# Expert rows fetched by the attention that follows the mixture stage

### Which function is being tuned?

```
x = x + 0.5 * ffn0(norm(x))        # stage a: experts choose their tokens
x = x + attention0(norm(x))        # stage b: causal, 16 heads of 16
x = x + 0.5 * ffn0(norm(x))        # stage c
x = x + 0.5 * ffn1(norm(x))        # stage d: mixture
xn = norm(x); x = x + xn + attention1(xn)   # stage e: 16 heads of 64, no mask
x = x + 0.5 * ffn1(norm(x))        # stage f: mixture, weights of stage d

# ffn1: 16 experts of inner width 128; each token goes to 4 of them
weights, indices = gate(x)                      # 4 scores and 4 experts a token
a = silu(h1) * h3                               # per expert
y = sum over the 4 experts of (a @ w2) * weight
z = silu(x @ ws1) * (x @ ws3) @ ws2             # shared expert, every token
ffn1 = y + z
```

### What was edited?

Stage `d` is called with `here = 1`: only its first group is collected there. For the other seven, `collect` stops after adding the shared expert, SP stores that, and SP also stores `back` and `coef` to a new DRAM tensor `picks`. `attention1` gets `o_rows` and `picks`. Its SP loads the picks of the next batch ahead of `xs`; its POOL, no longer a loop but written out for 7 batches, fetches the 16 tiles of rows in pairs 2 to 4 into two buffers (`take`, and `y`, whose content has been stored by then); its DVE adds them to `xs` in two to four instructions a step at (3, 0) to (4, 1), and the statistics, moments, roots and the normalisation move to (4, 2) up to (5, 3). Stage `f` collects all groups itself. In both mixture stages `factors()` is cut in four pieces, put between the first two groups' steps. At the beginning of the attention ACT splits two weights before the first transposes' copies, PE's transposes no longer wait for a weight, and POOL subtracts two of the four weights (`wl_pool`). The semaphores and two small tiles that this needs, and a smaller packing of small tiles, are left out below.

```diff
-def moe(nc, tag, x_in, x_out, xn_rows, o_rows, gate_w, w1, w3, w2, const):
+def moe(nc, tag, x_in, x_out, xn_rows, o_rows, picks, here, gate_w, w1, w3, w2, const):
...
                         again(g)
             for g in range(2, 4):
                 again(g)
+            if here < NG:
+                sp.wait_ge(factored, 1)
+                sp.dma_start(picks[0], back[:].rearrange("p t k -> p (t k)").bitcast(F32)).then_inc(picks_out, 16)
+                sp.dma_start(picks[1], coef[:].rearrange("p t k -> p (t k)")).then_inc(picks_out, 16)
             for g in range(NG):
                 if g + 4 < NG:
                     again(g + 4)
-                sp.wait_ge(used, g + 1)
+                if g < here:
+                    sp.wait_ge(used, g + 1)
+                else:
+                    sp.wait_ge(zo_used, g + 1)
                 sp.dma_start(ov[:, g * GT:(g + 1) * GT], xr[:, g % 2]).then_inc(out_stored[g % 2], 16)
                 if g + 2 < NG:
                     residual(g + 2)
             for part in range(2):
                 sp.wait_ge(out_stored[part], 16 * (NG // 2))
...
-            for t in range(NT):
+            for t in range(here * GT):
                 if t >= TAKE and t % GT == 0:
                     gp.wait_ge(used, (t - TAKE) // GT + 1)
                 for k in range(TOPK):
...
-            def factors():
-                st.link(dve.tensor_tensor_scan(flat(order), flat(keep), flat(q), 0.0, ALU.mult, ALU.add))
-                for k in range(TOPK):
-                    st.link(dve.scalar_tensor_tensor(each, order, float(TOPK - k), q, ALU.is_equal, ALU.mult))
-                    st.link(dve.scalar_tensor_tensor(each, each, 0.5, sc, ALU.mult, ALU.mult))
-                    st.link(dve.tensor_reduce(coef[:, :, k], each, AX.X, ALU.add))
+            def factor(k):
+                if k == 0:
+                    st.link(dve.tensor_tensor_scan(flat(order), flat(keep), flat(q), 0.0, ALU.mult, ALU.add))
+                st.link(dve.scalar_tensor_tensor(each, order, float(TOPK - k), q, ALU.is_equal, ALU.mult))
+                st.link(dve.scalar_tensor_tensor(each, each, 0.5, sc, ALU.mult, ALU.mult))
+                last = dve.tensor_reduce(coef[:, :, k], each, AX.X, ALU.add)
+                if k == TOPK - 1:
+                    last.then_inc(factored, 1)
+                else:
+                    st.link(last)
...
                 last.then_inc(zo_used, 1)
+                if g >= here:
+                    return
                 dve.wait_ge(zo_used, g + 1)
+                if g == 0:
+                    dve.wait_ge(factored, 1)
                 for k in range(TOPK):
                     for t in range(GT):
                         n = g * GT + t
...
-            factors()
             for g in range(NG):
                 z_mult(g, 0)
                 if g + 1 < NG:
                     split(g + 1, 0, zx_hi, pa, zx_lo)
                 z_low(g, 0)
+                if g < 2:
+                    factor(2 * g)
                 z_mult(g, 1)
                 if g + 1 < NG:
                     split(g + 1, 1, zx_hi, pa, zx_lo)
                 z_low(g, 1)
+                if g < 2:
+                    factor(2 * g + 1)
                 if g:
                     collect(g - 1)
             collect(NG - 1)
...
-def attention1(nc, tag, x_in, x_out, wq, wk, wv, wo, const):
+def attention1(nc, tag, x_in, x_out, o_rows, picks, wq, wk, wv, wo, const):
...
+        taken_rows = (take, y)
...
                     sp.wait_ge(sum_ready, b + 1)
+                    of_next = slice((b + 1) * GT * TOPK, (b + 2) * GT * TOPK)
+                    sp.dma_start(row[:].bitcast(F32), picks[0, :, of_next]).then_inc(picks_in, 16)
+                    sp.dma_start(coef[:], picks[1, :, of_next]).then_inc(picks_in, 16)
                     sp.dma_start(xs[:], xv[b + 1]).then_inc(xs_in, 16)
...
-            pe.wait_ge(wl_done, 1)
             for k in range(KC):
                 turn_x(k, f"x{k}", None, 0)
+            pe.wait_ge(wl_done, 1)
             project("q", 0, "q", None)
+            pe.wait_ge(wl_pool, 1)
+            project("k", 0, "k", None)
             pe.wait_ge(wl_done, 2)
-            project("k", 0, "k", None)
-            pe.wait_ge(wl_done, 3)
             for t in range(2):
                 project_v(0, t, f"v{t}", None)
-            pe.wait_ge(wl_done, 4)
+            pe.wait_ge(wl_pool, 2)
...
+            split_w(0)
+            split_w(1)
+            for k in range(KC):
+                job("x", k, 0, number(f"x{k}", None), 0)
+            split_w(2)
+            job("q", None, 0, number("q", None), 0)
+            split_w(3)
+            job("k", None, 0, number("k", None), 0)
+            for t in range(2):
+                job("v", (0, t), 0, number(f"v{t}", None), 0)
             for s in range(2):
...
-            def batch(b, first):
+            def fetch(k, b, first):
+
+                if k == 0:
+                    gp.wait_ge(picks_in, b * 32 + 32)
+                if k == 1 and not first:
+                    gp.wait_ge(stored, b * 16)
+                for t in range(GT):
+                    if k >= 2 and t % 2 == 0:
+                        gp.wait_ge(added, b * 2 * TOPK + ((k - 2) * 2 + t // 2 + 1))
+                    gp.indirect_dma_start(out=taken_rows[k % 2][:, t], out_offset=None, in_=o_rows,
+                                          in_offset=bass.IndirectOffsetOnAxis(ap=row[:, t * TOPK + k:t * TOPK + k + 1], axis=0)).then_inc(
+                                              taken[k % 2][t // 2], 16)
+
+            def batch(b, first, last_one):
                 for pr in range(PAIRS):
                     if pr == 2:
                         if not first:
                             gp.wait_ge(m_done, number("o1", b) + 1)
                         gp.wait_ge(xn_ready, b + 1)
                         gp.tensor_tensor(x_sum[:], xs[:], xn[:], ALU.add).then_inc(sum_ready, 1)
+                        if not last_one:
+                            fetch(0, b, first)
+                    if pr == 3 and not last_one:
+                        fetch(1, b, first)
+                        fetch(2, b, first)
+                    if pr == 4 and not last_one:
+                        fetch(3, b, first)
                     widen(b * PAIRS + pr, pr % 2)
 
-            batch(0, True)
-            with gp.Fori(1, BATCH) as b:
-                batch(b, False)
+            for n in (1, 3):
+                gp.wait_ge(wh_done, n + 1)
+                gp.tensor_tensor(w_lo[n][:], raw[:, n], w_hi[n][:].bitcast(F32), ALU.subtract).then_inc(wl_pool, 1)
+            batch(0, True, False)
+            for b in range(1, BATCH):
+                batch(b, False, b == BATCH - 1)
...
+            def add_rows(k, half_n, b):
+
+                if (k, half_n) == (0, 0):
+                    dve.wait_ge(xs_in, b * 16 + 32)
+                    dve.wait_ge(picks_in, b * 32 + 32)
+                if k:
+                    dve.wait_ge(added, b * 2 * TOPK + ((k - 1) * 2 + half_n + 1))
+                dve.wait_ge(taken[k % 2][half_n], b * 64 + (k // 2 + 1) * 32)
+                for t in range(half_n * 2, half_n * 2 + 2):
+                    n = t * TOPK + k
+                    last = dve.scalar_tensor_tensor(xs[:, t], taken_rows[k % 2][:, t], coef[:, n:n + 1], xs[:, t], ALU.mult, ALU.add)
+                last.then_inc(added, 1)
+
...
-            def next_norm(pr, s, batch):
-                if (pr, s) == (3, 2):
-                    tile_stats(batch)
-                if (pr, s) == (3, 3):
+            def next_norm(pr, s, b):
+                for part in {(3, 0): ((0, 0),), (3, 1): ((0, 1),), (3, 2): ((1, 0), (1, 1)), (3, 3): ((2, 0), (2, 1)),
+                             (4, 0): ((3, 0),), (4, 1): ((3, 1),)}.get((pr, s), ()):
+                    add_rows(*part, b)
+                if (pr, s) == (4, 2):
+                    dve.wait_ge(added, b * 2 * TOPK + 2 * TOPK)
+                    tile_stats()
+                if (pr, s) == (4, 3):
                     moments()
-                if (pr, s) == (4, 0):
+                if (pr, s) == (5, 0):
                     first_root()
                     better_root()
-                if (pr, s) == (4, 2):
+                if (pr, s) == (5, 1):
                     better_root()
                     better_root()
-                if (pr, s) == (4, 3):
+                if (pr, s) == (5, 2):
                     normalise(0, 2)
-                if (pr, s) == (5, 2):
+                if (pr, s) == (5, 3):
                     normalise(2, GT)
...
+            dve.wait_ge(wh_done, 1)
+            lo(w_lo[0][:], raw[:, 0], w_hi[0][:], wl_done)
+            for k in range(KC):
+                job("x", k, 0, 0, 0)
+            dve.wait_ge(wh_done, 3)
+            lo(w_lo[2][:], raw[:, 2], w_hi[2][:], wl_done)
+            job("q", None, 0, 0, 0)
+            job("k", None, 0, 0, 0)
...
```

(51 more changed lines are left out.)

7 lines of the change are left out of this document (4 added, 3 removed).

### What did one profiled run look like?

How to read it: one execution, slowest core, us unless ns; L and a number is a source line. 1 busy time by engine, 2 the same in 40 slices (tenths; PEclk the granted TensorE clock), 3 DMA queues, 4 the chain that set the end, 5 groups by cost and what they waited for, 6 DMA issues and landing times. The chain is left out here.

```text
span 4335.7 us, 71235 instructions
## 1 busy us (share of the span) xinstructions
PE 3418.2 (79%) x23668; PEld 2591.1 (60%) x23669; DVE 2393.8 (55%) x4826; ACT 2002.7 (46%) x4064; POOL 1191.0 (27%) x1028
## 2 busy tenths in 40 slices
PE   4599949988996399953994359999999999549843
PEld 4499935555555299942983235666566666339833
DVE  4644346666563644447554356655665565575634
ACT  1566614444451466644441136555655565444410
POOL 2244311221112144432645500000000000226455
PEclk6699969999995599975997679999999999769966
DMA  3343220000003234252553310000000000415533
GB/s 120 96 106 83 33 57 6 26 16 21 16 21 123 81 86 90 52 129 68 167 168 120 117 59 1 11 11 11 2 11 11 7 6 6 147 55 170 165 115 118
DMA packets 206714, 293.61 MB, mean 68 GB/s; under 512 B 30944, under 2 KB 167904, under 8 KB 206176
## 3 DMA queue, kind: packets, MB, share of 16 engines
q1 hardware_dynamic: 153440, 176.07, 12.2%
q0 software_dynamic: 52992, 113.82, 11.2%
HBM read 193.09 MB, written 96.73 MB: 67 GB/s over the span
## 5 line engine op out<-in xcount | busy, mean ns | idle before, releaser
L2408 ACT ACTIVATE e_prob<-e_s_ps,e_small 128x512 f32<-128x512 f32 x512 | 346.7, 684 | 172.0 <-PE e_t_ps L2298 87.1
L2519 DVE TENSOR_REDUCE e_small<-e_s_ps 128x2 f32<-128x1024 f32 x256 | 313.3, 1224 | 170.6 <-PE e_s_ps L2285 166.6
L2497 POOL TENSOR_TENSOR e_wide<-e_small,const 128x512 f32<-128x512 f32 x64 | 66.6, 1041 | 1024.0 <-DVE e_small L2592 1024.0
L1825 ACT ACTIVATE b_pt<-b_t_ps 128x1024 f32<-128x1024 f32 (+3 forms) x256 | 180.9, 706 | 306.9 <-PE b_t_ps L1757 305.9
L2319 PE MATMUL e_z_ps<-e_pt,e_v 128*64 128x512 f32 x1024 | 275.5, 617 | 0.4 <-DVE e_zf L2599 0.4
L2298 PE MATMUL e_t_ps<-const,e_prob 128*128 128x128 f32 x2048 | 268.8, 274 | 8.5 <-ACT e_pt L2397 5.3
L2298 PEld LDWEIGHTS e_t_ps<-const,e_prob 128*128 128x128 f32 x2048 | 234.6, 141 | 54.4 <-issue 20.2
L2008 DVE TENSOR_REDUCE b_small<-b_s_ps 128x2 f32<-128x1024 f32 (+3 forms) x256 | 209.7, 819 | 82.7 <-PE b_s_ps L1736 78.7
L2525 DVE COPY e_pt<-e_t_ps 128x512 f32<-128x512 f32 x256 | 175.4, 685 | 71.6 <-PE e_t_ps L2298 67.9
L692 DVE TENSOR_TENSOR ae_h_lo<-ae_hid,ae_h_hi 128x512 fp32r<-128x512 f32 x128 | 88.7, 693 | 205.9 <-ACT ae_h_hi L639 182.4
L692 DVE TENSOR_TENSOR ce_h_lo<-ce_hid,ce_h_hi 128x512 fp32r<-128x512 f32 x128 | 88.7, 693 | 206.0 <-ACT ce_h_hi L639 182.8
(11 more groups left out here) (741 smaller groups left out, 11252.4 us busy)
## 6 DMA issues: line engine op xcount, KB each, us to landing
o_rows_dram<-d_big SPq DMA_DIRECT2D x36, 512.0 KB
o_rows_dram<-f_big SPq DMA_DIRECT2D x36, 512.0 KB
ae_raw<-w_dram SPq DMA_DIRECT2D x16, 1024.0 KB
ce_raw<-w_dram SPq DMA_DIRECT2D x16, 1024.0 KB
d_big<-x_dram SPq DMA_DIRECT2D x16, 512.0 KB, 8.7
f_big<-x_dram SPq DMA_DIRECT2D x16, 512.0 KB, 9.2
d_raw<-m_dram SPq DMA_DIRECT2D x54, 128.0 KB, 3.5
f_raw<-m_dram SPq DMA_DIRECT2D x54, 128.0 KB, 3.4
```

The source lines that it names most:

```text
L1825: act.activation(pt[:, kt % 2, a, :, 0:width], t_ps[:, :, 0:width], ACT.Exp).then_inc(p_ready, 1)
L2408: act.activation(prob[:, at], s_ps[:, at], ACT.Exp, bias=nmx[:, at:at + 1], accum_out=sums[:, buf, h * QT + s:h * QT + s + 1]).then_inc(p_ ...
L2519: dve.tensor_reduce(nmx[:, at:at + 2], s_ps[:, at:at + 2], AX.X, ALU.max, negate=True).then_inc(mx_ready, 1)
```

### How long did it take before?

| What | us |
|---|---|
| median of 3 runs (lowest, highest) | 4349.98 (4341.11, 4354.35) |
| the profiled execution | 4337.88 |
| its span, first to last instruction | 4335.7 |
| PE busy in the span | 3418.2 (79%) |
| DVE busy | 2393.8 (55%) |
| ACT busy | 2002.7 (46%) |
| POOL busy | 1191.0 (27%) |

### What happened to the run time?

New time over old: 0.9742, so faster.

The changed kernel takes **4239.23 us** (median of 4 runs, 4237.00 to 4245.11), the kernel before beside it 4352.16 (4341.11 to 4361.45): ratio 0.9742, 95% interval 0.9722 to 0.9761, 113 us less. I had said 4248 (4222 to 4294). The profiled execution takes 4239.63 us with a span of 4237.8, so the spans differ by 97.9 us.

| Stretch | before | after | difference | predicted |
|---|---|---|---|---|
| start to the first gather of `d`'s tail | 2274.09 | 2278.95 | +4.9 | 0 |
| tail of `d`, to attention's first load | 235.38 | 128.47 | -106.9 | -105.3 |
| to the first scores | 44.64 | 29.86 | -14.8 | -12.3 |
| to the first maximum in the steps of batch 7 | 1008.55 | 1019.48 | +10.9 | +11 |
| to the first gather of `f`'s tail | 543.69 | 547.19 | +3.5 | 0 |

The account below looks back on a forecast made before the run. PE bounds the attention loop; `d`'s tail waits in a loop of gather trains, late releases and adds. Terms -105.3 - 12.3 + 11 + 4.3 = -102.3 give 4235.6 us profiled, 4248 at the median, range 4222 to 4294.

Parts of the forecast that it names:

- The late release: Tail of `d`: PE's release of group 0, 21.25 us late, goes; first collect 21.25 us earlier, at 2301.97.
- the factors' pieces: Tail of `d`: routing factors cut in four, two pieces on the chain; +4.0 us, bounds -4.3 and +5.6.
- The six intervals: Tail of `d`: six times between collects without a late release, at 13.98 us each, 83.9 us.
- (b): Rival, tail of `d`: late releases don't come from gathers, all four stay, 100.8 us lost again; 4349 us, chance 0.04.
- (d): Rival, tail of `d`: late releases belong to the profiled execution alone, the change gains 46 there; 4307 us, chance 0.04.
- My picture of a loop: Tail of `d`: a train of gathers, a late release at its end, adds, the next train; four releases sum to 100.8 us.
- the scores after one more projection's matmuls and copy: Beginning of `e`, last step: at most 3.59 us after v's second half, scores at 2541.8; whole part -12.3 us.
- The gathers' share of 4: Attention loop: 4 us added for late releases of the kind of `d`, from gathers in trains of four to eight.
- The DVE term: Attention loop: two steps get more DVE work than they have room for, 1 us a batch for both, 7 us.
- the two steps named: Attention loop: one with two halves of adds beside the moments, one where two root refinements meet z's and k's subtracts.
- (a): Rival: the attention loop pays for all of the adds, 47.6 us in place of 11; 4285 us, chance 0.15.
- (c): Rival: in attention PE's releases are held while gathers run, 20.2 us a batch, 141 us; 4378 us, chance 0.05.

Follow-up runs that it names:

- more_gathers_d: Changed kernel with 80 more gathers after the 16 in stage `d`, rows read by nobody, no adds: 4344.14 us, one run.
- pauses_before: Kernel before, POOL waiting after every four gathers until the first three landed, in both mixture stages' tails: 4275.84 us, ratio 0.9857.
- no_gathers_e: Changed kernel without the attention loop's gathers, adds kept on normalised tokens: 1008.6 us for the seven batches, against 1013.9 in two profiles from the same chip.
- narrow_adds_e: Changed kernel, attention loop's adds of fetched rows one column of 256 wide, gathers kept: 1017.1 us for the seven batches, against 1013.9 on the same chip.
- the experiment: Changed kernel with stage `f`'s routing factors in one block before the first multiply, as before: 4241.85 us, ratio 0.9758; tail of `f` 235.8 us against 229.5.

### Why was the prediction right, and where it was not?

**Tail of `d`** (-106.9 for -105.3). The late release is gone and no wait of ACT passes 6.1 us. The first collect comes 34.0 us after the first gather, for 31.9 predicted: with the factors' pieces it is 6.1 us later than without the late release, where I took 4.0 and bounded at 5.6. I had left out the fourth piece: in `d` too it stands with the third between the last release and the first collect (2306.76 to 2312.97 on DVE, but for 2.0 us of other work), as I had counted in `f`. The six intervals take 81.73 us for 83.9, since the first and the last are 12.92 and not 13.98; the last collect follows after 6.89 for 8.15, and the load 5.83 later for 6.14. That these sizes cancel to 1.6 us is luck. What I took as fact, that PE's release comes late beside a long train, was the step that decided; that it comes late because of the train `more_gathers_d` shows. Rivals (b) and (d) fall with it, (d) also by the 113 us that the unprofiled medians differ. My picture of a loop was too simple in two ways. That a late release ends with the train holds for three of the nine in the kernel before's `d`; six pass between gathers, one of the four of the earlier trace rows among them (2370.69, in a train until 2372.87). And the late releases are not worth their sum: there are 100.8 us of them in the earlier trace rows and 19.2 in a second row,

```profile
ACT d_xh L1097 <- remote: 19.2, 5, 6.6
```

but taking them away gained 37 us in `pauses_before`, since POOL's 161 us and its gaps stood next in line.

**Beginning of `e`** (-14.8 for -12.3, outside my -13.3 to -10). q starts 15.89 us after the load for 15.9 predicted. The step that failed is the last, "the scores after one more projection's matmuls and copy": the scores don't wait for v's copy, and follow 1.58 us behind the second half of v where I had up to 3.59; and the second half of v, whose predecessor is only copied, follows after 3.59 and not 4.28. POOL's first subtract began at 2418.40 inside DVE's (until 2420.02) and took 6.02 us; its second, with no such neighbour, 4.53. That is 1.49 us longer for 1.62 us of overlap, while DVE's kept its 2.28 us. The Trainium skill, page "SBUF — State Buffer", section "Who interferes with whom", says that such a pair takes turns; the trace agrees. It cost the path nothing, since k started only at 2427.71.

**Attention loop** (+10.9 for +11). Right in this pair of profiles, and that by chance: on one chip the price is 3.8 us. The gathers' share of 4 is near what `no_gathers_e` takes away, 5.3, but not for the reason given: in none of the profiles has the loop a single wait without a named engine, so no late releases of the kind of `d`. The DVE term had the wrong cause. Of the two steps named (means of batches 1 to 6, from one maximum to the next), (3, 3) went from 3.45 to 3.92 us and (5, 1) from 4.75 to 5.06, but (4, 0) gave back 0.92; (4, 1) and (4, 3) took 0.49 and 0.47 more; the pair from chip 12 shows the same five within 0.03 us. The adds' width is not what is paid, as `narrow_adds_e` shows; that the moved statistics and roots pay what the gathers don't is argued from these steps and not tested. Rivals (a) and (c) are out: the loop is 10.9 us longer in this pair and not 47.6 or 141, PE is busy 143.70 us of 146, and nothing is held in it.

**Stage `f`** (+4.5 for +4.3). Right at its place and right in sum by chance, as the experiment shows.

**Not foreseen.** 4.9 and 3.5 us lie ahead of the tails, most of it in the loops over expert tiles, whose code is the same. From the first token gather to the first gather of the tail they take 246.0 to 246.8 us in five profiles (the kernel before, `pauses_before`, three of the changed ones) and 249.2 to 250.7 in nine, in `d` and `f` alike. So the change is not the reason. Where the chip is on record, the five come from chips 12 and 15 and the nine from 9 and 11; the chips of the table's two profiles are not on record, but the kernel before's is in the faster group and the changed kernel's in the slower. That the chip is the reason is argued from this grouping, and not tested. It would also explain why the spans differ by 97.9 us and the medians by 113: the 8.4 us, and the part of the loop's 10.9 that is not its price, are not the change's. And I carried 12.1 us from the profiled execution to the median; the changed kernel's profiled execution lies 0.4 us from its median. Against that execution the forecast, 4235.6, was 4.0 us too low, and the carrying made it 8.8 too high.

### What carries over to other kernels?

When an engine is let go long after the work that it waits for has ended, look at what runs beside it, and test that neighbour alone: gathers that nobody reads, plain loads of the same bytes, a gap. A wait's total in the profile is not what removing it brings; look up what is next in line, here POOL's own 161 us. Here it paid to spread indirect gathers over a stretch where POOL is idle, and, where a train can't be avoided, to leave about 1 us free after every four. Compare single stretches of two profiles only where they come from the same chip, or look for a stretch whose code is the same in both.

### What was not expected of the hardware?

- In a train of indirect gathers without gaps (1.26 us each) PE's releases are held for up to 86.5 us. Some pass 1.4 to 8.8 us behind its last gather, as many and more between gathers (six of ACT's nine in the changed kernel's `f`). PE's own matmuls are slowed too: one projection took 19.5 us in place of 3.1. Plain loads at 2 MB in 9.4 us hold none.
- A gap of 1.0 us after four gathers is enough, 1.25 us after eight is not, 2.9 us after eight is. The first 16 gathers of a tail held no release for more than 2.3 us in any trace; later trains of 16 kept ACT idle for 10 to 16 us at a time. What the gap lets through, why it is PE that waits, and why not in the first 16, no run shows.
